# The first hidden block of chunks 1 and 3 kept in PSUM and split there, and a small mean negated by GpSimd

## What was changed

`IN_PSUM` was units 6 and 12 and is now 3, 6, 9 and 12. `WHOLE` was units 0, 3 and 9; now only unit 0 is whole (and unit 23, the last, as before). So the hidden blocks of units 3 and 9 are written to the PSUM bank of their up product, ScalarE casts their high part, VectorE makes their low part, and their down product runs in two float16 passes. The up product of unit n + 2 then waits for that low part. From chunk 2 on, the negated mean of x1 is made by GpSimd just before its power operation; ScalarE keeps the scaled variance.

```diff
-        IN_PSUM = [HID * c for c in (2, 4)]
-        WHOLE = [HID * c for c in range(LAST - 2) if HID * c not in IN_PSUM]
-        SPLIT = [n for n in range(UNITS - 1) if n not in WHOLE]
+        IN_PSUM = [HID * c for c in range(1, LAST - 2)]
+        SPLIT = list(range(1, UNITS - 1))
...
             def moments2(c):
                 i = slice(c * TILES, (c + 1) * TILES)
                 act.wait_ge(bn2_done, c + 1)
-                act.activation(vareps2[:, i], mean_m2_2[:, i, 2], ACT.Identity, scale=1.0 / (D * XS * XS), bias=eps[:, 1:2])
-                act.mul(negmean2[:, i], mean_m2_2[:, i, 1], -1.0).then_inc(act_moments2_done, 1)
+                act.activation(vareps2[:, i], mean_m2_2[:, i, 2], ACT.Identity, scale=1.0 / (D * XS * XS),
+                               bias=eps[:, 1:2]).then_inc(act_moments2_done, 1)
...
                 else:
+                    pool.wait_ge(bn2_done, c + 1)
+                    pool.tensor_scalar(negmean2[:, i], mean_m2_2[:, i, 1], -1.0, None, ALU.mult).then_inc(negmean2_done, 1)
                     pool.wait_ge(act_moments2_done, c - 1)
                 pool.tensor_tensor(rstd2[:, i], vareps2[:, i], minus_half[:, 0:TILES], ALU.pow).then_inc(rstd2_done, 1)

             def shift_of_x1(c):
+                pool.wait_ge(negmean2_done, c - 1)
                 half = slice(c * TILES + 2, (c + 1) * TILES)
                 pool.wait_ge(rstd2_done, c + 1)
...
             def normalise2(c, tiles):
+                if c >= 2:
+                    pool.wait_ge(negmean2_done, c - 1)
                 pool.wait_ge(rstd2_done, c + 1)
```

More of the change, by code:

```diff
@@ L130, in build @@
         last_first_bank_read = sem("last_first_bank_read")
-        act_moments2_done = sem("act_moments2_done")
+        act_moments2_done, negmean2_done = sem("act_moments2_done"), sem("negmean2_done")
         bn2_done, moments2_done, rstd2_done, x1n_done = sem("bn2_done"), sem("moments2_done"), sem("rstd2_done"), sem("x1n_done")
```

## The computation

```python
def ln(x): return (x - mean(x)) / sqrt(var(x) + 1e-5)

# per batch of 64 rows, causal
scores = ln(x) @ ctx.T * 128 ** -0.5
scores = where(tril, scores, -inf)
x = x + tanh(g_xattn[0]) * (softmax(scores) @ ctx)

wg, wu, wd = w_gate / 127, w_up / 127, w_down / 127
n = ln(x)
h = silu(n @ wg.T) * (n @ wu.T)          # 384 hidden
x = x + tanh(g_ffn[0]) * (h @ wd.T)
```

## Baseline

| | |
|---|---|
| time, median of 3 | 71.03 us (70.8 to 71.59) |
| profiled execution | 71.19 us, span 69.4 us |
| busy over the span | PE 61.8, DVE 55.7, ACT 53.3, POOL 57.9 us |
| granted TensorE clock | 1.00 |
| 36.98 to 41.79 us (units 6 to 8) | PE 4.81, DVE 4.42, ACT 4.31, POOL 4.46 us busy of 4.81 |
| 41.79 to 46.32 us (units 9 to 11) | PE 4.53, DVE 4.19, ACT 4.28, POOL 4.11 us busy of 4.53 |
| 46.32 to 51.19 us (units 12 to 14) | PE 4.81, DVE 4.57, ACT 4.61, POOL 4.52 us busy of 4.87 |
| smallest GpSimd operation of the second phase (L765, 128x2) | 0.19 us |

### Profiler output for the unedited kernel

One profiled execution on the slowest core, in us unless ns is written; L12 is line 12 of the kernel. 1 busy time (PEld: TensorE's weight loads), 2 busy tenths in 40 slices (PEclk: granted clock), 3 DMA queues, 4 the chain that ended last, 5 costly groups with the idle time before them and its releaser, 6 DMA issues.

```text
span 69.4 us, 1957 instructions
## 1 busy us (share of the span) xinstructions
PE 61.8 (89%) x682; PEld 43.5 (63%) x682; DVE 55.7 (80%) x148; ACT 53.3 (77%) x131; POOL 57.9 (83%) x94
## 2 busy tenths in 40 slices
PE   4999679999899759988989999999999989999950
PEld 4997558667666636535747777659557737647940
DVE  0199661899989999999988998998996593896960
ACT  5103689899978979886799799898998998889100
POOL 5679998889999699999999997999979999769300
PEclk9999999999999999999999999999999999999999
DMA  0999999999999100000000300301202103003044
GB/s 0 279 315 378 368 359 357 337 353 350 338 299 242 25 0 0 9 0 0 0 0 0 151 9 0 151 0 46 105 0 117 44 0 151 0 0 151 0 155 147
DMA packets 8408, 9.09 MB, mean 131 GB/s; under 512 B 720, under 2 KB 5456, under 8 KB 8400
## 3 DMA queue, kind: packets, MB, share of 16 engines
q1 hardware_dynamic: 8400, 8.98, 39.7%
HBM read 6.88 MB, written 2.10 MB: 129 GB/s over the span
## 4 chain that ended last, share of the span: by engine, by line
PE 66%; DVE 18%; ACT 5%; POOL 3%; issue 3%; DVEq 0%
PE ps_v L356 15%; PE ps_x L228 6%; DVE x L562 6%; PE ps_s L300 6%; PE ps_s L299 6%; PE ps_t L243 6%; PE ps_s L258 6%; PE ps_v L300 4%; PE ps_v L299 4%; PE ps_v L281 4%; DVE bn L584 3%; PE ps_t L295 3%; ACT xcT L420 3%; PE ps_x L299 3%; DVE x1T_lo L600 2%
## 5 line engine op out<-in xcount | busy, mean ns | idle before, releaser
L792 POOL TENSOR_TENSOR hT_lo<-hT,hT_hi 128x512 f16<-128x512 f32 x14 | 16.2, 1161 | 2.2 <-ACT hT_hi L460 2.1
L611 DVE SCALAR_TENSOR_TENSOR hT<-ps_s,act_g 128x512 f32<-128x512 f32 x16 | 10.9, 688 | 3.6 <-ACT act_g L451 2.2
L428 ACT ACTIVATE probs<-ps_s,negmax,rstd 128x64 f32<-128x64 f32 x32 | 10.4, 411 | 0.6 <-POOL negmax L752 0.6
L356 PE MATMUL ps_v<-wd_half,hT_hi 128*128 128x128 f16 x76 | 10.3, 219 | 0.3 <-POOL hT_lo L792 0.3
L451 ACT ACTIVATE act_g<-ps_v 128x512 f32<-128x512 f32 x16 | 9.5, 599 | 1.2 <-PE ps_v L300 1.2
L356 PE MATMUL ps_v<-wd_half,hT_lo 128*128 128x128 f16 x76 | 10.3, 219 | 0.0
L771 POOL TENSOR_SCALAR x1n<-x,negmean,rstd 128x128 f32<-128x128 f32 x22 | 9.7, 457 | 0.2
L460 ACT CAST hT_hi<-hT 128x512 f16<-128x512 f32 x15 | 9.2, 616 | 0.6 <-DVE hT L611 0.6
L356 PEld LDWEIGHTS ps_v<-wd_half,hT_hi 128*128 128x128 f16 x76 | 7.4, 98 | 3.4 <-POOL hT_lo L792 1.9
L299 PE MATMUL ps_s<-x1T_hi,wu 128*128 128x512 f16 x24 | 9.1, 379 | 0.0
L300 PE MATMUL ps_s<-x1T_lo,wu 128*128 128x512 f16 x24 | 9.1, 379 | 0.0
(11 more groups left out here) (91 smaller groups left out, 144.9 us busy)
## 6 DMA issues: line engine op xcount, KB each, us to landing
x_sb<-in_x SPq DMA_DIRECT2D x8, 256.0 KB, 4.3
keys<-in_keysT SPq DMA_DIRECT2D x8, 256.0 KB, 5.3
values_sb<-in_vals SPq DMA_DIRECT2D x8, 256.0 KB, 7.5
out_y<-y SPq DMA_DIRECT2D x7, 256.0 KB, 2.0
out_y<-y SPq DMA_DIRECT2D x2, 128.0 KB, 1.8
wg_int<-in_w_gate SPq DMA_DIRECT2D x1, 192.0 KB, 7.3
wu_int<-in_w_up SPq DMA_DIRECT2D x1, 192.0 KB, 7.1
wd_int<-in_w_down SPq DMA_DIRECT2D x1, 192.0 KB, 6.1
```

Source lines behind the costliest of these rows:

```text
L356: mm = pe.matmul(down_bank(c, t)[:, t * P:(t + 1) * P], part[:, t * P:(t + 1) * P], w[:, k, :], start=first, stop=(n == (UNITS - 2 if c == ...
L428: op = act.activation(probs[:, c % 2, t, :], ps_s[c % 2][:, t * S:(t + 1) * S], ACT.Exp, scale=rstd1[:, i:i + 1], bias=negmax[:, c, t:t + 1])
L611: dve.scalar_tensor_tensor(out=hidden(n), in0=ps_u[n % 2][:], scalar=UP_SHIFT, in1=act_g[:, n % 3], op0=ALU.mult, op1=ALU.mult).then_inc(h ...
L792: pool.tensor_tensor(hT_lo[:, m % 6], hidden(n), hT_hi[:, m % 6], ALU.subtract).then_inc(h_lo_done, 1)
```

## Measured

Slower: a run takes 0.86% more time than it did.

The changed kernel takes 71.80 us (median of 20, 71.29 to 72.45) against 71.17 us for the kernel before on the same chip (20 runs): a ratio of 1.0086, 95% interval 1.0060 to 1.0111. It is slower by 0.6 us, where 70.7 us was forecast.

What follows compares the result with a forecast made beforehand. TensorE seemed to set the pace, but the ScalarE and VectorE loop was taken to limit the gain from its 0.88 us saving. Gains of 0.18 and 0.12 us sum to 0.30 us off 71.03 us: 70.7 us, range 70.2 to 71.2.

Steps and rivals of the forecast that it cites:

- GpSimd's negation, 0.19 us per chunk, fits into periods of 4.78 us and costs nothing.: GpSimd, once per chunk: the negated mean, about 0.19 us, should fit into periods of 4.78 us, with no cost counted.
- Nothing happens ahead of unit 6.: Feed-forward start, where the chain goes through GpSimd: no change expected, as the extra cast falls into idle time.
- Nothing changes behind unit 15.: End of the feed-forward phase: the forecast's sum held no term for this stretch.
- The split units save 0.44 us each on TensorE, but the loop of ScalarE and VectorE keeps it.: Down products of units 3 and 9: 0.88 us saved on TensorE; what exceeds 0.30 us becomes short TensorE waits.
- Without the negated mean, ScalarE's loop takes 4.78 us per chunk.: Silu-to-silu loop, chunks 2 to 4: 4.78 us instead of 4.90; chunks 2 and 3 give 0.18 us, chunk 4 0.12.
- The strongest way to be slower: TensorE waits for GpSimd's low part of unit 3c + 2; five chunks lose 0.19 us each, loop gains nothing: 72.0 us.
- Over 1% slower: Whole kernel: outcome slower by more than 1%, chance 0.05.

## Review

### Why the prediction was wrong

The forecast was 70.7 us, 0.3 us faster; the change made the kernel slower by 0.86% (interval 0.60 to 1.11%), about 0.6 us.

Some words first. A unit is one hidden block of 128, three to a chunk. For a split unit GpSimd subtracts a float16 low part, 1.16 us each, unless the block stays in PSUM, and TensorE's down product of the unit needs it. Once per chunk GpSimd also does the power operation for a later chunk's normalisation, 1.0 us, between two of these low parts; the new negation stands just ahead of it. The loop of ScalarE and VectorE is: silu of a chunk's first unit, VectorE's product, ScalarE's cast of it, and only then the next silu.

**The main cause is the negated mean on GpSimd.** Alone it made the kernel 1.40% slower (0.98 to 1.82%), about 1.0 us; the PSUM split alone gave a ratio of 0.9965 (0.9927 to 1.0002). One negation lengthens GpSimd's stretch from one low part to the next from 2.35 to 2.66 us, and in some of these stretches TensorE waits for GpSimd. The stages, from the starts of ScalarE's silus of units 0, 6 and 15 and the span of each profiled execution (us):

| kernel | units 0 to 6 | 6 to 15 | 15 to the end | sum | ratio of times |
|---|---|---|---|---|---|
| before | 8.99 | 14.64 | 17.31 | 40.94 | |
| changed | 9.39 | 14.43 | 17.59 | 41.41 | 1.0086 |
| PSUM split alone | 9.01 | 14.67 | 17.34 | 41.02 | 0.9965 |
| negation alone | 9.39 | 14.95 | 17.57 | 41.91 | 1.0140 |
| changed, chunks 2 and 3 negated by ScalarE | 8.99 | 14.42 | 17.64 | 41.05 | 0.9997 |
| changed, chunk 7 negated by ScalarE | 9.39 | 14.51 | 17.26 | 41.16 | 1.0036 |
| changed, without the two new waits | 9.26 | 14.43 | 17.54 | 41.23 | 1.0069 |

Each row is one trace. Where two kernels should have the same stage, the traces agree within 0.09 us.

Point by point:

- *GpSimd's negation, 0.19 us per chunk, fits into periods of 4.78 us and costs nothing.* This is the step that failed. It compared a busy time with a period, and a period says nothing of the order inside. The low part of a chunk's third unit stands behind the power operation in GpSimd's stream, and TensorE needs it by a certain time. At two places TensorE already took GpSimd's low part as soon as it was there in the kernel before: ahead of unit 6, where the low part of unit 2 ended at 36.31 us and the down product started at 36.36 us, and behind the first gate and up products of unit 18, where the low part of unit 15 ended at 56.97 us and the down product started at 57.03 us. There was no slack for what the change put ahead of them: 0.40 us came through at the first place and 0.31 us at the second.
- *Nothing happens ahead of unit 6.* Also wrong, and at the place where the forecast had itself noted that the chain goes through GpSimd. It counted only the extra cast there, not the negations of chunks 2 and 3. Together they cost 0.40 us, less than twice 0.31 us: GpSimd had idle time there in the kernel before, such as the 0.12 us ahead of the power operation at 33.91 us, and that took up a part. With these two alone moved back to ScalarE, the stage was 8.99 us again, as before, and the ratio 0.9997 (0.9966 to 1.0028).
- *Nothing changes behind unit 15.* The sum had no term for it, and that was wrong too. The last negation, of chunk 7, moved the down product of unit 15 from 57.03 to 57.40 us, and from there TensorE runs without a break to its last product. With the negated mean of chunk 7 alone moved back, the last stage fell from 17.59 to 17.26 us and the ratio to 1.0036 (1.0006 to 1.0066).
- *The split units save 0.44 us each on TensorE, but the loop of ScalarE and VectorE keeps it.* Borne out: with the split alone the stage of units 6 to 15, which holds both shorter down products, was 14.67 us against 14.64 us, and each of its three chunks took 4.88 to 4.90 us, the 4.90 us of the loop. TensorE now waited for VectorE's low part of x1 ahead of a chunk's first gate. TensorE had 66% of the chain of the kernel before, and of the 0.88 us taken from it no gain could be resolved; the interval allows at most 0.5 us.
- *Without the negated mean, ScalarE's loop takes 4.78 us per chunk.* Nearly right: the three chunks of the changed kernel took 4.87, 4.77 and 4.79 us. So units 6 to 15 took 14.43 us, 0.21 us less than before, where the forecast had 0.30 us. Against the split alone (14.67 us) it is 0.24 us, 0.08 us per chunk instead of 0.12 us.
- *The strongest way to be slower* was named rightly, GpSimd's low part behind the power operation and the negation, at 72.0 us. Its condition, that five chunks pay 0.19 us each, was not what came: the operation lengthened GpSimd's stretch by 0.24 us and its wait by 0.07 us, only two stretches of the changed kernel paid, the early one 0.40 us and the late one 0.31 us, and the loop did gain. Over 1% slower had been given a chance of 0.05; at 0.86% it did not come to that.

In the traces the two halves do not simply add. With the negation alone the middle stage was 14.95 us, with the split too 14.43 us. The chain with the negation alone holds both whole down products, 0.89 us each: that of unit 3 ahead of GpSimd's stretch, and that of unit 9 behind TensorE's wait for the low part of unit 8. With the split too, the chain of the middle stage runs through ScalarE and VectorE. So the split, for which no gain was resolved by itself, took back what the negation cost in the middle. This is read from one trace of each kernel. The times do not resolve it: the two ratios multiply to 1.0105, inside the interval of the changed kernel. That the shorter down products are the reason was not tried apart.

On the wait: with the second wait the step from `rstd` to `shift` is 1.19 us and GpSimd's chain has a separate piece of its sequencer (`POOLq`, 0.02 us) ahead of the shift; with that wait taken away the step is 1.11 us and the chain has no such piece, as in the kernel before (1.09 us). The Trainium skill, Perfetto Trace Analysis, "Identifying Dependency Chains", says that an instruction which waits on several engines may get extra semaphore instructions ahead of it. The trace fits that, with the difference that both waits here were for results of GpSimd itself; that the piece is such an instruction is a reading.

### What to carry to other kernels

A small operation moved to another engine delays what stands behind it in that engine's stream, whatever the engine's busy share: find the next result out of that stream that someone waits for, and add the whole step, wait included. Here there were two places where GpSimd handed over just in time. The early one turned two negations, 0.3 us each, into 0.40 us of the kernel's time, the late one turned one into 0.31 us, while 0.88 us cut from the engine that led the chain gave no gain that could be resolved. When a change has two parts, look at each alone on paper first: of these, the split had almost no gain to give by itself, and the moved negation had a gain of 0.2 us in the middle, seen only next to the split, against a cost of 0.7 us at the two ends.

### What was unexpected of the hardware

A semaphore wait on a result of the same engine that had been ready for over 1 us still cost GpSimd 0.07 us where it stood right behind the power operation. Where it stood behind a low part it cost nothing that shows: the normalisation started 1.14 us after the low part with the wait (44.68 to 45.82 us) and 1.14 us after it without (44.99 to 46.13 us).

ScalarE needed 0.21 us for the 128x4 negation, but its next operation started 0.12 us after the start of the negation; on GpSimd it needed 0.23 us, and the next one started 0.19 us after it. So the move gave back less on one side than it took on the other.
